# Second layer of a two-layer graph network: native fp32 products, transposed q, k, v blocks, and a last stage by pairs of units

**Trace summary.** One profiled execution on the slowest core, in us unless ns is written; L12 is line 12 of the kernel. 1 busy time (PEld: TensorE's weight loads), 2 busy tenths in 40 slices (PEclk: granted clock), 3 DMA queues, 4 the chain that ended last, 5 costly groups with the idle time before them and its releaser, 6 DMA issues.

```text
span 710.8 us, 9862 instructions
## 1 busy us (share of the span) xinstructions
PE 672.4 (95%) x3743; PEld 559.1 (79%) x3743; DVE 553.8 (78%) x477; ACT 445.1 (63%) x366; POOL 15.7 (2%) x21
## 2 busy tenths in 40 slices
PE   4999999999888999999999999999999988988997
PEld 3777899999866888888888888888888876676443
DVE  6786677776667988888889889888888859758652
ACT  4465777775633877777677777776767756636341
POOL 2000000000000000000000000000000000310000
PEclk9899999999999999999999999999999999899998
DMA  8997466786374799999999999999999954730000
GB/s 334 384 359 272 177 269 269 281 320 230 132 266 161 294 358 382 356 364 367 360 356 373 353 370 362 366 362 370 343 380 358 342 203 141 297 120 1 1 1 23
DMA packets 19638, 196.52 MB, mean 276 GB/s; under 512 B 2449, under 2 KB 2577, under 8 KB 4514
## 3 DMA queue, kind: packets, MB, share of 16 engines
q1 hardware_dynamic: 19618, 196.25, 72.2%
HBM read 195.84 MB, written 0.39 MB: 276 GB/s over the span
## 4 chain that ended last, share of the span: by engine, by line
PE 79%; DVE 9%; ACT 6%; DMA 2%; issue 2%; SPq 0%; POOL 0%; ACTq 0%; DVEq 0%
PE ps L1059 21%; PE ps L1060 20%; PE ps L1061 20%; DVE wlo L661 4%; ACT whi L392 3%; PE ps L1429 2%; PE ps L1163 2%; PE ps L1295 2%; PE ps L1438 1%; PE ps L1174 1%; PE ps L1102 1%; DMA raw<-stream_d 1%; DMA raw<-w1b_d 1%; PE ps L1422 1%; PE ps L1423 1%
## 5 line engine op out<-in xcount | busy, mean ns | idle before, releaser
L661 DVE TENSOR_TENSOR wlo<-raw,whi 128x3072 fp32r<-128x3072 f32 (+2 forms) x121 | 394.4, 3262 | 58.8 <-ACT whi L392 58.2
L392 ACT ACTIVATE whi<-raw 128x3072 fp32r<-128x3072 f32 (+2 forms) x121 | 327.5, 2708 | 66.2 <-PE ps L1061 60.9
L1059 PE MATMUL ps<-whi,xTh 128*128 128x512 f32 (+2 forms) x510 | 199.5, 391 | 10.0 <-DVE wlo L661 8.3
L1060 PE MATMUL ps<-wlo,xTh 128*128 128x512 f32 (+2 forms) x510 | 193.8, 380 | 0.0
L1061 PE MATMUL ps<-whi,xTl 128*128 128x512 f32 (+2 forms) x510 | 193.8, 380 | 0.0
L1059 PEld LDWEIGHTS ps<-whi,xTh 128*128 128x128 f32 x510 | 96.9, 190 | 31.1 <-issue 8.3
L1061 PEld LDWEIGHTS ps<-whi,xTl 128*128 128x128 f32 x510 | 96.7, 190 | 19.5
L1060 PEld LDWEIGHTS ps<-wlo,xTh 128*128 128x128 f32 x510 | 97.0, 190 | 16.7 <-issue 0.2
L1059 PE MATMUL ps<-whi,oTh 128*128 128x384 f32 x312 | 106.6, 342 | 3.2 <-DVE oTl L770 1.7
L1060 PE MATMUL ps<-wlo,oTh 128*128 128x384 f32 x312 | 105.4, 338 | 0.0
L1061 PE MATMUL ps<-whi,oTl 128*128 128x384 f32 x312 | 105.3, 338 | 0.0
(11 more groups left out here) (257 smaller groups left out, 511.6 us busy)
## 6 DMA issues: line engine op xcount, KB each, us to landing
raw<-stream_d SPq DMA_DIRECT2D x113, 1536.0 KB, 8.3
raw<-stream_d SPq DMA_DIRECT2D x6, 768.0 KB, 6.8
raw<-fw_d SPq DMA_DIRECT2D x1, 4418.0 KB, 13.3
raw<-stream_d SPq DMA_DIRECT2D x2, 1152.0 KB, 5.2
raw<-stream_d SPq DMA_DIRECT2D x1, 1280.0 KB, 5.6
raw<-w1b_d SPq DMA_DIRECT2D x1, 1024.0 KB, 5.0
raw<-w1b_d SPq DMA_DIRECT2D x2, 512.0 KB, 6.8
qkv<-g_d SPq DMA_DIRECT2D x1, 768.0 KB, 11.7
```

The source lines that it names most:

```text
L392: nc.scalar.activation(whi[:, k % S, 0:n], raw[:, k % R, 0:n], ACT.Copy).then_inc(hi_ready, 1)
L661: V.tensor_tensor(wlo[:, k % S, 0:n], raw[:, k % R, 0:n], whi[:, k % S, 0:n].bitcast(F32), ALU.subtract).then_inc(lo_ready, 1)
L1059: mm(out, sh, wh, start=first, stop=False, skip_group_check=shared)
L1060: mm(out, sh, wl, start=False, stop=False, skip_group_check=shared)
```

**Starting point.**

| what | us |
|---|---|
| span | 710.8 |
| TensorE busy | 672.4 (95%) |
| VectorE busy | 553.8 (78%) |
| ScalarE busy | 445.1 (63%) |
| last product of the first layer done, its residual added on VectorE from | 578.51 |
| residual after the second layer's graph and mix parts added on VectorE from | 639.09 |
| residual before the store added on VectorE from | 707.06 |
| granted clock, 610 to 620, 620 to 630, 630 to 700, 700 to 711 us | 0.88, 0.78, 1.00, 0.79 |

**Reference program.**

```python
def _L1_gnn_ref(...):            # gat_conv: h = x @ W, scores over edges, softmax per dst, weighted sum
    h = jax.nn.relu(gat_conv(x, src, dst, W1, a_src1, a_dst1, b1, 4))     # 768 -> 256, 4 heads
    h = jax.nn.relu(gat_conv(h, src, dst, W2, a_src2, a_dst2, b2, 1))     # 256 -> 256
    h = jax.nn.relu(h @ Wm1 + bm1)
    return h @ Wm2 + bm2                                                  # 256 -> 768
def _reference_tuple_inner(x, w_qkv, w_proj, b_proj):                     # 12 heads, as called here
    q = _l2_norm(q)                       # t / norm(t, axis=-2), over the nodes
    kT = _l2_norm(k).transpose(0, 1, 3, 2)
    D_inv = 1.0 / (N + jnp.einsum('bhnd,bhd->bhd', q, kT.sum(axis=-1)))
    attn_matrix = jnp.einsum('bhnd,bhdn->bhdn', q, kT) * D_inv[..., None]
    matrix = jnp.einsum('bhnd,bhdn->bdhn', v, kT)
    y = jnp.einsum('bdhn,bhdn->bhnd', matrix, attn_matrix)                # so y = q * k * k * v * factor per column
    return y @ w_proj + b_proj
def _ssinf3(x, P, C, W1, b1, W2, b2, G1, g1b, G2, g2b):  # 8 segments, 64 members of 16 -> 32 -> 16, top 4 each
    z = jnp.einsum('nd,sdr->nsr', xf, P)
    scores = jnp.einsum('nsr,smr->nsm', z, C)
    topv, topi = jax.lax.top_k(scores, K)
    w = jax.nn.softmax(topv, axis=-1)
    h = jax.nn.gelu(jnp.einsum('nsr,nskrh->nskh', z, W1g) + b1g)
    yl = jnp.einsum('nskh,nskhr->nskr', h, W2g) + b2g
    comb = jnp.einsum('nskr,nsk->nsr', yl, w)
    return jax.nn.gelu(comb @ G1 + g1b) @ G2 + g2b
```

**Modification.** In the second layer, x transposed is kept in plain fp32 (`xTf`), and the weights of q, k, v, of the graph's first product and of both output projections are used as they land, in native fp32 products; there is no rounding and no remainder for them. q, k and v come in 18 blocks of 128 by 128 with the weights as the stationary operand, so they come out transposed. Squares, sums and the final multiply read them from PSUM. The last stage packs two segments into one first product (128 rows: z high, z low, z high again, bias rows; weights high, high, low), which gives one product of 256 columns for each segment pair instead of two of 512 for four segments. Its loop goes by pairs of units, with three banks for the spread weights. The loads have another order and other conditions, the bias rows are added in the shade of the layer norm, and the layer norm, its transposes and copies, the last product, the last residual and the store go by halves.

```diff
+            for c in range(L1 - 1, L1 + 6):
                 if c == L1:
                     sp.wait_ge(x_ready, 1)
                     sp.dma_start(pa[:, 0:1024], ga_d).then_inc(ga_in, 16)
+                    sp.dma_start(wsm, wsm_d).then_inc(wsm_in, 16)
                 sp.wait_ge(lo_ready, c - R + 1)
                 load(c, c)
-
-            sp.wait_ge(lo_ready, L1 + 6)
-            sp.dma_start(fbase[:, 0:NF], fw_d).then_inc(fw_in, 16)
-            sp.wait_ge(l1_pe, 5)
-            sp.dma_start(qkv[:, 0:2 * D], g2_d).then_inc(g2_in, 16)
-            sp.wait_ge(lo_ready, L1 + 8)
-            for i, (g, at, place) in enumerate(w1b):
-                a = 2048 * g + at
-                sp.dma_start(place, w1b_d[:, a:a + (1024 if g else 2048)]).then_inc(w1b_in, 16)
-            sp.wait_ge(x_ready, 4)
-            sp.dma_start(out_d, xres[:]).then_inc(out_in, 16)
-            sp.wait_ge(out_in, 16)
+            sp.wait_ge(used, L1 + 1)
+            load(L1 + 6, L1 + 6)
+            for i, done in enumerate((4, 8, 12)):
+                sp.wait_ge(block_out, done)
+                load(L1 + 7 + i, L1 + 7 + i)
+            sp.wait_ge(mlp_out, 1)
+            sp.dma_start(w1[3], w13_d).then_inc(w13_in, 16)
+            for i, done in enumerate((16, 18)):
+                sp.wait_ge(block_out, done)
+                load(L1 + 10 + i, L1 + 10 + i)
+            for half in range(2):
+                sp.wait_ge(x_ready, 4 + half)
+                sp.dma_start(out_d[:, half * HALF:(half + 1) * HALF], xres[:, half * HALF:(half + 1) * HALF]).then_inc(out_in, 16)
...
+            def w1_round(p):
+
+                if p < 3:
+                    act.wait_ge(landed[(L1 + 6 + p) % R], landed_at(L1 + 6 + p))
+                else:
+                    act.wait_ge(w13_in, 16)
+                copy(w_ab[p], w1[p], w1_rounded)
...
+            def w1_split(p):
+                dve.wait_ge(w1_rounded, p + 1)
+                V.scalar_tensor_tensor(w_ab[p], w_ab[p].bitcast(F32), CST, w1[p], ALU.mult, ALU.add).then_inc(w_ab_ready, 1)
...
+            for b in range(KD):
+                ins = V.scalar_tensor_tensor(yT[:, b * P:(b + 1) * P], yT[:, b * P:(b + 1) * P],
+                                             fct[:, b:b + 1], k2[:, b * P:(b + 1) * P], ALU.mult, ALU.mult)
+            link(ins)
+            V.memset(zz.rearrange("p (s q r) -> p s q r", s=8, q=4)[:, :, 3, 2:16], 0.0)
+            V.memset(zz.rearrange("p (s q r) -> p s q r", s=8, q=4)[:, :, 3, 0:2], 1.0).then_inc(wy_ready, 1)
+            dve.wait_ge(block_out, 16)
+            V.tensor_tensor(yT[:, 0:512], ps[:, 4, :], yT[:, 0:512], ALU.mult).then_inc(y4_ready, 1)
+            w1_split(1)
+            w1_split(2)
+            w1_split(3)
+            dve.wait_ge(block_out, 18)
+            V.tensor_tensor(yT[:, 512:D], ps[:, 1, 0:256], yT[:, 512:D], ALU.mult).then_inc(y4_ready, 1)
             residual(3, 2, F_out, 2)
 
 
             layernorm(4)
...
             def weigh_hidden(u, d):
...
                 b = hg[:, 512 * d:512 * d + 512]
-                V.tensor_tensor(b, b, ps[:, 4 + d % 2, :], ALU.mult).then_inc(weighted, 1)
-
-            with dve.Fori(0, UNITS, 4) as u:
-                for d in range(4):
-                    weigh_hidden(u + d, d)
-            residual(4, 2, F_out, 3)
+                V.tensor_tensor(b, b, ps[:, SPREAD[u % 3], :], ALU.mult).then_inc(weighted, 1)
+
+            for u in range(UNITS):
+                weigh_hidden(u, u % 4)
...
-            keep_busy(24, 7)
+            keep_busy(4, 7)
+            bias((0, 1), 32, 2, first=True, last=True).then_inc(bias_out, 1)
+            keep_busy(12, 7)
             transpose6(xn, 3)
-            keep_busy(14, 7)
-            x_split(3)
-            up_chunk(L1, L1, 256, 5)
-            up_chunk(L1 + 1, L1 + 1, 512, 0)
-
-            def l1(s, v):
-                pe.wait_ge(s, v)
-
...
+            there(L1)
+            for t in range(KD):
+                if t % 3 == 0:
+                    pe.wait_ge(xf_ready[t // 3], 1)
+                ins = mm(ps[:, 5, 0:256], xTf[:, t * P:(t + 1) * P], part_of(L1, 256 * t, 256), start=t == 0, stop=t == KD - 1)
+            ins.then_inc(used, 1)
+
+            def qkv_block(j):
+
+                i = j // 4
+                c, n = L1 + 1 + i, 512 if i < 4 else 256
+                if j % 4 == 0:
+                    there(c)
+                for t in range(KD):
+                    ins = mm(ps[:, BLOCK[j][0], BLOCK[j][1]:BLOCK[j][1] + P], part_of(c, t * n + (j % 4) * P, P), xTf[:, t * P:(t + 1) * P],
+                             start=t == 0, stop=t == KD - 1)
+                ins.then_inc(block_out, 1)
+
+            pe.wait_ge(bias_added, 1)
+            qkv_block(0)
+            qkv_block(1)
+            pe.wait_ge(diag_ready, 10)
+            mm(ps[:, 6, :], ones[:], L1D, start=True, stop=True).then_inc(spread4_out, 1)
+            for j in range(2, 7):
+                qkv_block(j)
+            pe.wait_ge(A_ready, 10)
             for h in range(4):
                 ins = nc.tensor.transpose(ps[:, 6, h * P:(h + 1) * P], L1Z[:, h * P:(h + 1) * P], ident[:])
-            ins.then_inc(l1_pe, 1)
-            l1(l1_act, 6)
+            ins.then_inc(AT4_out, 1)
+            qkv_block(7)
+            pe.wait_ge(gh_copied, 1)
+            pe.wait_ge(AT4_copied, 1)
             for h in range(4):
                 ins = mm(ps[64 * (h % 2):64 * (h % 2) + 64, 7, (h // 2) * P:(h // 2 + 1) * P],
                          gqm[:, 64 * h:64 * h + 64], L1AT[:, h * P:(h + 1) * P], start=True, stop=True)
-            ins.then_inc(l1_pe, 1)
-            tr6(qkv[:, D:2 * D], 2)
-            wsm = raw[:, (NCH - 1) % R, :]
-            l1(landed[(NCH - 1) % R], landed_at(NCH - 1))
...
+            def rows_768(lhs, rhs, first, last):
+
+                for half in range(2):
+                    ins = mm(ps[:, 2 + half, 0:HALF], lhs, rhs[:, half * HALF:(half + 1) * HALF], start=first, stop=last)
+                return ins
+
+            pe.wait_ge(q_squared, 2)
+            qkv_block(16)
+            pe.wait_ge(relu_ready, 6)
+            pe.wait_ge(wy_ready, 1)
+            there(L1 + 9)
+            for t in range(2):
+                rows_768(gT2[:, t * P:(t + 1) * P], part_of(L1 + 9, D * t, D), t == 0, False)
+            qkv_block(17)
+            for t in range(KD):
+                pe.wait_ge(y4_ready, 1 + t // 4)
+                if t == 2:
+                    there(L1 + 10)
+                ins = rows_768(yT[:, t * P:(t + 1) * P], part_of(L1 + 9, PR0 + D * t, D) if t < 2
+                               else part_of(L1 + 10, D * (t - 2), D), False, t == KD - 1)
+            ins.then_inc(F_out, 1)
+
...
-            ready(L1 + 6)
-            down((2, 3), L1 + 6, 0, (0, 1, 2), xhf, xlf).then_inc(used, 1)
-            ready(L1 + 7)
-            down((2, 3), L1 + 7, 0, (3, 4, 5), xhf, xlf).then_inc(used, 1)
...
+            for t in range(KD):
+                if t % 3 == 0:
+                    pe.wait_ge(xf_ready[t // 3], 2)
+                ins = mm(ps[:, 5, 0:P], PW[:, t * P:(t + 1) * P], xTf[:, t * P:(t + 1) * P], start=t == 0, stop=t == KD - 1)
+            ins.then_inc(zT_out, 1)
+            for t in range(KD):
+                ins = mm(ps[:, 0, 0:P], xTf[:, t * P:(t + 1) * P], PW[:, t * P:(t + 1) * P], start=t == 0, stop=t == KD - 1)
+            ins.then_inc(z_out, 1)
+            pe.wait_ge(zT_copied, 1)
+            mm(ps[:, 4, :], zTs, CB, start=True, stop=True).then_inc(scores_out, 1)
+            pe.wait_ge(zz_ready, 1)
+            for p in range(4):
+                ins = nc.tensor.transpose(ps[:, 1, p * P:(p + 1) * P], zz[:, p * P:(p + 1) * P], ident[:])
+            ins.then_inc(zz_out, 1)
...
             def hidden(u):
 
                 wait(pe, gelu_done, u - 3)
-                b, g = u // 2, u % 2
-                cols, own = slice(b * P, (b + 1) * P), slice(512 * g, 512 * g + 512)
-                mm(ps[:, u % 4, :], w_a[g][:, cols], z_a[:, own], start=True, stop=False)
-                mm(ps[:, u % 4, :], w_b[g][:, cols], z_b[:, own], start=False, stop=True).then_inc(hid_out, 1)
+                b, g = unit(u)
+                for i in range(2):
+                    p = 2 * g + i
+                    ins = mm(ps[:, u % 4, 256 * i:256 * i + 256], w_ab[p][:, b * P:(b + 1) * P], z_ab[:, 256 * p:256 * p + 256],
+                             start=True, stop=True)
+                ins.then_inc(hid_out, 1)
 
             def spread_weights(u):
 
-                wait(pe, weighted, u - 1)
-                b, g = u // 2, u % 2
-                mm(ps[:, 4 + g, :], expand[:, b * P:(b + 1) * P], wTs[:, 512 * g:512 * g + 512],
+                wait(pe, weighted, u - 2)
+                b, g = unit(u)
+                mm(ps[:, SPREAD[u % 3], :], expand[:, b * P:(b + 1) * P], wTs[:, 512 * g:512 * g + 512],
...
-            for u in range(UNITS):
-                if u + 4 < UNITS:
-                    hidden(u + 4)
```

(181 more changed lines are left out.)

448 lines of the change are left out of this document (215 added, 233 removed).

**Effect.** The edit saved 4.2% of the run time.

The changed kernel took 682.87 us (median of four runs, 677.15 to 683.70) where the kernel before took 711.88 us in the runs beside it (710.84 to 712.43): a ratio of 0.9577 (of the means), 95% interval 0.9523 to 0.9630. In a second set of runs it took 680.94 us against 709.41 us, a ratio of 0.9593 (0.9557 to 0.9630).

What follows compares the result with a forecast made beforehand. From 578 us on, changing waits were taken as the bound: TensorE alternating with VectorE's halves and score chains, then TensorE and the gelu round trip. Savings of 7, 3.5, 1 to 2, 7 and 2 us sum to 20 to 21: 691.5 us, range 685 to 699.

Steps and rivals of the forecast that it cites:

- The second layer: First piece, 578.5 to the residual at 639.1: without halves, native products total 46.5 us, ending near 632, saving 7 us.
- A native fp32 product of 128 columns: Second layer, TensorE: 0.12 us a record, two records each, so 0.245 us; eighteen blocks of six make 26.5 us.
- The row products of 384 columns: Second layer, TensorE: 16 products at 0.68 us each, 10.9 us together.
- the small products: Second layer, TensorE: about 6.5 us of the 46.5 us of products.
- waits on the factor chain: Second layer: 2 us of waits for the factor chain, added to 46.5 us of products.
- The loop: Last stage, 32 units at 1.2 us: half the hidden columns and pairs give 0.95 to 1.0 us a unit, 7 us less.
- the near floor: Loop of the last stage: VectorE's 0.69 us a unit becomes the near floor.
- The tail: After the loop: bias rows leave it and the last product overlaps its gelu by halves, 2 us less.
- the low clock: Tail: the last product's 4.48 us was noted as taken at a low clock.
- Between the stages: Second piece, residual to loop: 3.5 us less before the maxima of the scores, 1 to 2 us less after them.
- A slower kernel: Native fp32 at twice the time per record and late projection-weight loads: 26 us more against 20 saved, 718 us; chance 0.04.

**Why the prediction was wrong: the direction held, the terms of the second layer were too dear.**

**The main cause.** The kernel became 29 us faster. The largest part, 11.7 us, came out of the second layer: VectorE's order no longer holds the weight remainders ahead of the chains of small steps, and TensorE computes blocks of q, k and v while these chains run. With dead subtractions of the old sizes put back in VectorE's old places, read by nobody, the second layer's stretch grew from 48.9 to 58.5 us, 9.6 us more, and the whole kernel took 689.43 us. With all small products moved behind the first 16 blocks, same products and same arithmetic, the stretch took 68.1 us, longer than the 60.6 of the kernel before. TensorE's own arithmetic gave nothing: its useful work in the stretch rose from 41.5 to 45.0 us, and its dummies and idle time fell from 19.1 to 3.9 us.

The 9.6 us are what the remainders cost in the changed order; how the 11.7 us divide in the old one is not shown. The trace of the kernel before shows three things that stood together. Two remainders (6.62 us) ran ahead of the arithmetic of the first scores. The second softmax was held up for some 1.8 us by a remainder of 2.55 us, and then for 3.3 us, it seems, by an instruction of GpSimd (shown in the last section). And the 24 dummies laid under it, at a granted clock of 0.50 (619 to 624 us), held TensorE until 624.31 us, where the softmax was ready at 622.75: another 1.6 us. The instruction of GpSimd, the dummies and ScalarE's roundings were not put back by themselves.

**The second layer was forecast at 7 us less, and was 11.7.** This is the step that failed first, with 4.7 us of a miss of 8.6 (the loop and the tail follow with 1.8 and 2.0). The mechanism was named rightly: without the halves of the weights, TensorE's native products set the time. Its terms were too dear. A native fp32 product of 128 columns was put at 0.245 us, read from a group of 12 whose 2.96 us in the chain hold its start and its end; in a long stretch twelve records, six products, take 1.34 us, 0.223 each. That is 2.4 us over 18 blocks. The row products of 384 columns were put at 0.68 us and took 10.56 / 16 = 0.66, 0.3 us in all; the small products were put at 6.5 us and took about 5.2. For waits on the factor chain 2 us were added, with no row behind them; once the blocks had begun TensorE waited 0.5 us in all. These make 5.5 us. Against them, the products began 5.6 us behind the residual and not 4.5; the rest is rounding.

The Trainium skill says in "FP8 and Floating Point Precision", section TensorE Precision Notes, that true FP32 takes four passes through the array. The rows agree roughly: the native products of 384 columns took 0.645 us each in the stretch of four (2.58 us for eight records), and the fp32r products of the same width followed each other at 0.173 us, a factor of 3.7.

**The loop was forecast at 7 us less, and was 8.8.** The two parts that were named, the hidden pass left out and the pairs, are both real. A steady unit took 1.235 us before. With one pass and single units it took 1.006, with the old number of columns and pairs 1.09, and with both 0.895. So the pass is worth 0.19 to 0.23 us a unit. The pairs are worth 0.11 us with the third bank for the spread weights kept, and 0.15 us together with that bank and the other packing. The forecast started from 1.2 us a unit, took 0.23 us off for the columns and came to 0.95 to 1.0: it named the pairs and left almost nothing for them. In the loop as a whole 1.5 us of the gain are lost again to a low clock at its start, without which the loop takes 28.05 us. VectorE's multiply of 0.68 us, which the forecast called the near floor, is not it: it waits 8.3 us in all for ScalarE's gelu, the gelu 15.3 us for TensorE's hidden products, and TensorE was busy for 24.8 of the last 25.4 us of the loop. The loop is still TensorE's.

**The tail was forecast at 2 us less, and was 4.0.** With the bias rows back ahead of the last product, and that product waiting for both gelus, the tail took 9.33 us where it took 7.91. So these two give 1.4 us, a little less than was said. Another 1.6 us is clock: the last product took 4.48 us before and 2.86 after, with the same shape and columns. The granted clock from 700 us on was 0.79 in the mean before, down to 0.50, and 1.00 after. With the old form of the tail put back alone the clock stayed at 1.00 and the product took 2.85 us, so the old form does not by itself bring the low clock; what did is open. The last 0.9 us lies behind the last product, from its end to the end of the span (3.8 before, 2.9 after), where residual and store now go by halves; that was not tried by itself. The forecast named the low clock and counted nothing for its going.

**Between the stages it was nearly right.** From the residual to the maxima 3.0 us fell away where 3.5 were forecast, and from the maxima to the loop 0.9 where 1 to 2 were. No run took these apart.

**The first layer ended 1.2 us earlier, which was not forecast.** Seven profiled executions with the changed first layer ended it between 573.7 and 577.3 us, so this is no more than their spread. The spread goes with the granted clock at the kernel's start: it was 0.95 and 0.98 in the first and second 100 us of the kernel before and of the changed one, and 0.97 and 1.00 in the two executions that ended the layer at 573.7 and 573.8 us.

**A slower kernel was held possible and did not come.** The forecast gave 0.04 to it, for the case that native fp32 runs at twice the time per record in a long stretch and that late loads stall TensorE. The records ran slightly faster than in the short stretch, and the largest wait of TensorE for a load behind the first layer was 0.7 us in any of these traces.

**What to carry to other kernels.**

A dearer form of a product can be the faster one when the cheaper form needs work on another engine: look at what that work stands in front of, not at how busy the engine is. Here VectorE was busy for 46 of 60.6 us in the second layer, so it was never full; yet about 20 us of subtractions that nobody read, put back in its order, made the changed kernel's stretch 9.6 us longer. When small dependent steps share a core with large independent products, cut the large ones fine and lay a block or two between every two steps: without that the stretch took 68.1 us and not 48.9. When TensorE's busy time is read, take the dummy products off first. And take the price of a product from a long stretch of them: from twelve it came out 10% too high here.

**What the runs showed of the hardware.**

**A VectorE instruction behind one of GpSimd.** In the kernel before, the multiply with accumulation over 128 by 128 in the second softmax took 3.55 us; in the changed kernel the same instruction took 0.29 us. The two timelines in the kernel before, VectorE's and GpSimd's:

```profile
618.49 3.55 DVE L965 SCALAR_TENSOR_TENSOR gz<-gz,cnt 128x128 f32<-128x128 f32 x1 [0.47 <-ACT gz L601]
```

```profile
618.27 3.62 POOL L373 TENSOR_TENSOR whi<-ident 128x2048 fp32r<-128x2048 f32 x1
```

They end at 622.04 and 621.89 us, which fits a short one held until the long one was done. The long one makes `expand`, the matrix that spreads the routing weights; the change moves it from GpSimd to ScalarE, and the 3.3 us on the softmax's chain go. The Trainium skill describes it in "SBUF — State Buffer", section SBUF: two separate sides: the port pair that VectorE and GpSimd share is an exclusive lock, and an operation of VectorE with two inputs in SBUF waits for one of GpSimd that reads SBUF and started first. The rows agree with it (GpSimd began 0.22 us earlier); no run here moved that one instruction alone.

**The granted clock after idle time.** In the experiment with all small products behind the first 16 blocks, TensorE was busy for 2.57 and 4.53 us in two stretches of 10 us, and the clock went to the lower of its two levels, 1.2 GHz (start:end, length, busy us and instructions of PE, PEld, DVE, ACT and POOL, granted clock, DMA share, GB/s):

```profile
605.00:615.00 10.00, 2.57 (x13) 1.83 (x14) 5.96 (x11) 4.49 (x12) 1.33 (x1) 0.57 0.00 0
615.00:625.00 10.00, 4.53 (x12) 2.77 (x12) 6.20 (x18) 5.96 (x10) 1.33 (x1) 0.50 0.00 0
```

So waits that are laid bare are paid twice, once as idle time and once in the products that follow: two 128 by 256 products took 2.04 us there and about 1.0 at full clock. Idle time alone does not tell when the clock falls: in the kernel before it was 0.50 from 704 to 706 us, and in the changed kernel 0.58 from 644 to 646 us, with TensorE busy for 2.00 and 1.97 of these 2 us.
